# Shift, scale and gate of a norm from two dense products, on eight cores

### What is the reference?

```python
ada = jax.nn.silu(c) @ W_ada + b_ada
shift_msa, scale_msa, gate_msa, shift_mlp, scale_mlp, gate_mlp = jnp.split(ada, 6, axis=-1)
h = layernorm(x) * (1.0 + scale_msa) + shift_msa
x = x + gate_msa * attention(h, W_qkv, b_qkv, W_proj, b_proj)
h = layernorm(x) * (1.0 + scale_mlp) + shift_mlp
x = x + gate_mlp * (gelu(h @ W_fc1 + b_fc1) @ W_fc2 + b_fc2)
```

### What was edited?

For all norms but the first (layer 0, norm 0), "mods" and the gate become one step, "ada". Two products of 432 columns, with `sB` as the stationary operand, give shift, scale and gate as rows on all partitions. ScalarE copies the shift and scale rows to `mod_rows` and the gate to `gate`. GpSimd multiplies the rows with the identity, and VectorE sums each product along its free axis, which leaves the columns. The gate of layer 0's attention keeps its own step.

Further: the first fill of `v_unit` goes from VectorE to GpSimd; the scaling of gains goes from behind the last split of layer 0's keys to the first "share"; the moves of layer 0's query tiles 2 and 3 (`rows_q` on SP) are put behind the move of the maxima of tile 1; the scheduler takes layer 1's product as possible from 60 us and layer 2's from 100 us; and most values of `HEAD_START`, which set the priorities, are others, so that the order on every engine is new.

```diff
@@ -152,14 +152,14 @@
-    "mods": (("PE", 2.0), ("DVE", 0.6)), "gate": (("PE", 0.55), ("ACT", 0.3)),
+    "mods": (("PE", 2.0), ("DVE", 0.6)), "gate": (("PE", 0.55), ("ACT", 0.3)), "ada": (("PE", 1.5), ("ACT", 0.8), ("POOL", 1.5), ("DVE", 0.85)),
-    "rows_q": (("PE", 0.3), ("ACT", 0.6), ("SP", 2.4)), "rows_k": (("PE", 0.3), ("DVE", 0.45), ("SP", 2.4)),
+    "rows_q": (("PE", 0.3), ("ACT", 0.6), ("SP", 3.0)), "rows_k": (("PE", 0.3), ("DVE", 0.45), ("SP", 2.4)),
...
 INPUTS_AT = {("var", 0, 0, 0): 4.5, ("mods", 0, 0): 5.5, ("qkv", 0, 0): 6.5, ("var", 0, 1, 0): 8.4, ("var", 0, 2, 0): 8.4,
-             ("var", 0, 3, 0): 8.4, ("mods", 0, 1): 12.0, ("gate", 0, 0): 12.0, ("gate", 0, 1): 12.0}
+             ("var", 0, 3, 0): 8.4, ("ada", 0, 1): 12.0, ("gate", 0, 0): 12.0, ("ada", 1, 0): 60.0, ("ada", 2, 0): 100.0}
...
@@ -203,7 +203,17 @@
 }
 FREES = {"fc2": "DVEB", "fc1_b": "WIDE"}
 IN_TURN = {"max": "DVE", "max_early": "DVE", "max_late": "DVE", "rows_k": "DVE", "turn_k": "DVE", "spread_d": "DVE",
-           "exp": "ACT", "rows_q": "ACT", "spread_a": "ACT", "qkv": "ACT", "qkv_side": "ACT", "var": "POOL", "head_var": "POOL", "head_rstd_q": "POOL"}
+           "exp": "ACT", "rows_q": "ACT", "spread_a": "ACT", "qkv": "ACT", "qkv_side": "ACT", "var": "POOL", "head_var": "POOL", "head_rstd_q": "POOL", "ada": "POOL"}
+
+
+def mods_made(l, i):
+
+    return ("ada" if l or i else "mods", l, i)
+
+
+def gate_made(l, i):
+
+    return ("ada" if l or i else "gate", l, i), "ACT"
 
 
 def weighted(t, part, l):
...
@@ -308,19 +318,22 @@
             last_fc2 = put(("fc2", *s), (("fc2_a", *s), "PE"))
             if e:
                 also((("fc2_a", *s), "PE"), (("fc2", l, t, e - 1), "DVE"))
-        return put(("add", l, t), last_fc2, last(("gate", l, 1)))
+        return put(("add", l, t), last_fc2, gate_made(l, 1))
 
     start = ("turn_k", 0, NT - 1)
-    put(("load", LAST), *[(("fc2", 0, t, 0), "PE") for t in range(NT)], *[(("mods", 0, i), "PE") for i in range(2)],
-        *[(("gate", 0, g), "PE") for g in range(2)])
+    put(("load", LAST), *[(("fc2", 0, t, 0), "PE") for t in range(NT)], (("mods", 0, 0), "PE"), (("gate", 0, 0), "PE"), (("ada", 0, 1), "PE"))
     for l in range(LAYERS):
         ready = ("load", LAST) if l == LAST else start
-        for i in range(2):
-            put(("mods", l, i), following("mods", last(("mods", l, i))), last(ready) if l or i else None)
-        for g in range(2):
-            put(("gate", l, g), following("gates", last(("gate", l, g))), last(ready))
+        if l == 0:
+            put(("mods", 0, 0))
+            put(("gate", 0, 0), last(ready))
+        for i in range(2) if l else [1]:
+            put(("ada", l, i), following("ada", last(("ada", l, i))), last(ready))
     for t in range(NT):
         chain_pre(0, t, None)
+    also((("ada", RMS, 0), "DVE"), (("share", 0, 0), "DVE"))
+    for t in range(PARTED[0], NT):
+        also((("rows_q", 0, t), "SP"), last(("max_rows", 0, PARTED[0] - 1, SOON, NH2 - 1)))
     for l in range(LAYERS):
         tiles = range(query_tiles(l))
         for t, part in [(t, SOON) for t in tiles if t < PARTED[l]] + [(t, LATE) for t in tiles]:
...
@@ -871,6 +891,13 @@
                     take(ACT_BANK, act_read, *step)
                     two(ps[:, ACTB, 0:C], sB[:, 0], sB[0:ONE + 1, 1], ada[l][:, cols],
                         ada_tail[l][:, cols]).then_inc(gates_psum, 1)
+                if kind == "ada":
+                    pe.wait_ge(silu_ready, 2)
+                    pe.wait_ge(ada_in[l], 48)
+                    cols = slice(ADA[2 * step[2]] * C, (GATES[step[2]] + 1) * C)
+                    take(ACT_BANK, act_read, *step)
+                    two(ps[:, ACTB, 0:3 * C], sB[:, 0], sB[0:ONE + 1, 1], ada[l][:, cols],
+                        ada_tail[l][:, cols]).then_inc(ada_psum, 1)
                 if kind in ("max", "max_early", "max_late"):
                     t = step[2]
                     part, first_head, count = scored_heads(step)
...
@@ -1047,6 +1074,15 @@
                 if kind == "gate":
                     act.wait_ge(gates_psum, no(*step) + 1)
                     act.activation(gate[:, l, step[2]], ps[:, ACTB, 0:C],
+                                   ACT.Copy).then_inc(act_read, 1)
+                if kind == "ada":
+                    n, i = no(*step), step[2]
+                    act.wait_ge(ada_psum, n + 1)
+                    if n:
+                        act.wait_ge(mods_picked, n)
+                    act.activation(mod_rows[:].rearrange("p s c -> p (s c)"), ps[:, ACTB, 0:2 * C],
+                                   ACT.Copy).then_inc(mods_copied, 1)
+                    act.activation(gate[:, l, i], ps[:, ACTB, 2 * C:3 * C],
                                    ACT.Tanh if l == RMS else ACT.Copy).then_inc(act_read, 1)
                 if kind == "max_rows":
                     t, part, hh = step[2:]
...
@@ -1182,10 +1221,8 @@
             def flat_lower(t0, t1):
                 return q_rows[CLEAR:P, t0:t1].rearrange("p t h q -> p (t h q)").bitcast(F32)
 
-            def units():
-
-                link(dve.memset(v_unit[0][:], 0.0))
-                dve.memset(v_unit[0][:, :, :, HD:HD + 1], 1.0).then_inc(units_made, 1)
+            def broadcast_silu():
+
                 dve.wait_ge(silu_ready, 1)
                 dve.tensor_copy(sB[:], sT[:].unsqueeze(2).broadcast_to([P, 2, P])).then_inc(silu_ready, 1)
 
...
@@ -1238,8 +1275,17 @@
                                               ps[0:TAIL, DVEB, P + shift:P + scale + 1]), *step)
                     for m, r in ((mod, P), (mod_tail, TAIL)):
                         last = dve.tensor_scalar(m[0:r, l, scale:scale + 1], m[0:r, l, scale:scale + 1], 1.0,
+                                                 1.0, ALU.add, ALU.mult)
+                    last.then_inc(mods_ready, 1)
+                if kind == "ada":
+                    g, n = step[2], no(*step)
+                    scale = 2 * g + 1
+                    dve.wait_ge(mods_picked, n + 1)
+                    for m, r, picks in ((mod, P, mod_picks[:]), (mod_tail, TAIL, mod_tail_picks[0:TAIL])):
+                        link(dve.tensor_reduce(m[0:r, l, 2 * g:scale + 1], picks, AX.X, ALU.add))
+                        last = dve.tensor_scalar(m[0:r, l, scale:scale + 1], m[0:r, l, scale:scale + 1], 1.0,
                                                  one_gain[0:r, g:g + 1] if l == RMS else 1.0, ALU.add, ALU.mult)
-                    last.then_inc(mods_ready, 1)
+                    last.then_inc(mods_summed, 1)
                 if kind in ("max", "max_early", "max_late"):
                     n = use(MAX_BANKS, *step)
                     t = step[2]
...
@@ -1262,6 +1308,8 @@
                 if kind == "share":
 
                     t, n = step[2], no(*step)
+                    if step == ("share", 0, 0):
+                        scale_gains()
                     dve.wait_ge(max_split, last_split)
                     link(dve.tensor_tensor(taken[:].rearrange("p s (n h) -> p s n h", n=NH2), mx_parts[:, t, :, :, 0:HALF],
                                            mx_parts[:, t, :, :, HALF:2 * HALF], ALU.add))
...
@@ -1313,7 +1361,7 @@
                         link(dve.bn_aggr(mv[:, after], st[:, after]))
                         dve.tensor_scalar(v, v, LN_EPS, None, ALU.add).then_inc(var_ready, 1)
                     if step == ("var", 0, 0, 0):
-                        units()
+                        broadcast_silu()
                 if kind == "xn":
                     t, after = step[2:]
                     x = xa[:] if after else X[:, t]
...
@@ -1326,8 +1374,6 @@
                         dve.tensor_scalar(xn[:, after], x, r, None, ALU.mult).then_inc(x_normed, 1)
                     else:
                         dve.tensor_scalar(xn[:, after], x, m[:, 0:1], r, ALU.subtract, ALU.mult).then_inc(x_normed, 1)
-                if step == ("split_k", 0, NT - 1):
-                    scale_gains()
                 if kind == "logits":
 
                     n = no(*step)
...
@@ -1484,6 +1530,18 @@
                     n, after = no(*step), step[3]
                     pool.wait_ge(var_ready, n + 1)
                     signal(pool.tensor_tensor(rstd[:, after], mv[:, after, 1:2], half[:], ALU.pow), rstd_ready, n + 1)
+                    if step == ("var", 0, 0, 0):
+                        link(pool.memset(v_unit[0][:], 0.0))
+                        signal(pool.memset(v_unit[0][:, :, :, HD:HD + 1], 1.0), units_made, 1)
+                if kind == "ada":
+                    n = no(*step)
+                    pool.wait_ge(mods_copied, n + 1)
+                    if n:
+                        pool.wait_ge(mods_summed, n)
+                    for r, picks, c0 in ((P, mod_picks[:], 0), (TAIL, mod_tail_picks[0:TAIL], P)):
+                        last = pool.tensor_tensor(picks, mod_rows[0:r, :, c0:c0 + r],
+                                                  ident[0:r, 0:r].unsqueeze(1).broadcast_to([r, 2, r]), ALU.mult)
```

(36 more changed lines are left out.)

### Where does the old version spend its time?

One profiled execution on the slowest core, in us unless ns is written; L12 is line 12 of the kernel. 1 busy time (PEld: TensorE's weight loads), 2 busy tenths in 40 slices (PEclk: granted clock), 3 DMA queues, 4 the chain that ended last, 5 costly groups with the idle time before them and its releaser, 6 DMA issues.

```text
span 467.1 us, 11437 instructions; the slowest of 8 cores (457.5 to 467.1 us)
## 1 busy us (share of the span) xinstructions
PE 406.6 (87%) x4346; PEld 302.3 (65%) x4346; DVE 313.6 (67%) x853; ACT 257.7 (55%) x609; POOL 87.1 (19%) x110
## 2 busy tenths in 40 slices
PE   7887999999978699989997799987899988797865
PEld 4645666777855466657675575767678886684534
DVE  7572788677468667877734778876867566666631
ACT  6542676666734363646775466735577655443631
POOL 2470000000685440000021100000000522202000
PEclk9965799999998897999999999998999999997997
DMA  6131041060021601000011211000000011110000
GB/s 159 39 109 43 2 136 38 2 236 6 8 82 32 184 10 31 3 2 2 2 30 46 64 41 32 2 2 1 2 1 2 2 30 30 30 31 0 2 1 6
DMA packets 11787, 17.29 MB, mean 37 GB/s; under 512 B 2060, under 2 KB 10553, under 8 KB 11586
## 3 DMA queue, kind: packets, MB, share of 16 engines
q1 hardware_dynamic: 11735, 16.58, 12.1%
HBM read 8.64 MB, written 0.07 MB: 19 GB/s over the span
## 4 chain that ended last, share of the span: by engine, by line
PE 57%; DVE 15%; ACT 9%; issue 7%; DMA 4%; POOL 4%; SPq 2%; ACTq 0%; DVEq 0%; POOLq 0%
PE ps L846 9%; PE ps L921 9%; PE ps L847 9%; PE ps L884 9%; PE ps L904 8%; PE ps L984 7%; DVE mx L1250 3%; POOL hrstd L1491 3%; ACT probs L1065 3%; DMA q_rows<-mx_moving 3%; DVE hid L1367 3%; PE ps L827 2%; DMA k_rows<-k_flat 1%; PE ps L842 1%; ACT hT_tail L1089 1%
## 5 line engine op out<-in xcount | busy, mean ns | idle before, releaser
L1250 DVE TENSOR_REDUCE mx<-ps 128x2 f32<-128x512 f32 (+3 forms) x212 | 136.5, 674 | 44.1 <-PE ps L884 43.0
L1065 ACT ACTIVATE probs<-ps 128x512 f32<-128x512 f32 x208 | 114.5, 590 | 42.9 <-PE ps L904 42.0
L884 PE MATMUL ps<-k_rows,q_rows 128*128 128x256 bf16 (+4 forms) x320 | 80.4, 330 | 7.6 <-DVE mx L1250 4.0
L904 PE MATMUL ps<-q_rows,k_rows 128*128 128x128 bf16 x832 | 76.7, 231 | 7.1 <-DMA q_rows<-mx_moving 4.1
L904 PEld LDWEIGHTS ps<-q_rows,k_rows 128*128 128x128 bf16 x832 | 58.2, 104 | 26.9 <-ACT probs L1065 10.5
L1486 POOL TENSOR_TENSOR rstd<-mv,half 128x1 f32<-128x1 f32 x29 | 16.0, 551 | 297.3 <-DVE mv L1314 229.6
L921 PE MATMUL ps<-probs,v_unit 128*32 128x128 f32 x1664 | 63.2, 281 | 0.3
L1367 DVE SCALAR_TENSOR_TENSOR hid<-hid,hid_x 128x640 f32<-128x640 f32 x50 | 41.0, 826 | 26.1 <-ACT hid L1117 21.1
L846 PE MATMUL ps<-hT,main 128*128 128x128 f32 x250 | 50.4, 284 | 2.9 <-ACT hT_tail L1089 2.1
L921 PEld LDWEIGHTS ps<-probs,v_unit 128*32 128x32 f32 x1664 | 41.2, 110 | 12.7 <-issue 5.8
L847 PE MATMUL ps<-hT_tail,tail 128*128 128x128 f32 x250 | 48.9, 278 | 0.0
(11 more groups left out here) (170 smaller groups left out, 539.9 us busy)
## 6 DMA issues: line engine op xcount, KB each, us to landing
q_rows<-q_flat SPq DMA_DIRECT2D x39, 108.0 KB
k_rows<-k_flat SPq DMA_DIRECT2D x30, 108.0 KB
main<-in_main SPq DMA_DIRECT2D x1, 2666.0 KB, 11.3
main<-in_main SPq DMA_DIRECT2D x3, 720.0 KB, 6.9
ada<-in_ada SPq DMA_DIRECT2D x3, 432.0 KB
main<-in_main SPq DMA_DIRECT2D x4, 216.0 KB
q_rows<-mx_moving SPq DMA_DIRECT2D x40, 4.0 KB
ada<-in_ada SPq DMA_DIRECT2D x1, 288.0 KB
```

The source lines that it names most:

```text
L884: last = pe.matmul(bank[:, i * width:(i + 1) * width], q_rows[0:rows, t, first_head + i], k_rows[l % 2][0:rows, kts[0]:kts[-1] + 1, first_ ...
L904: last = pe.matmul(bank[:, i * P:(i + 1) * P], k_rows[l % 2][:, kt, g * G + i], q_rows[:, t, g * G + i], start=True, stop=True)
L1065: act.activation(flat(probs[:, n % RING]), ps[:, KEYB + bank % 2], ACT.Exp).then_inc(key_read, 1)
L1250: dve.tensor_reduce(mx[:, t, part, first_head:first_head + count], scores, AX.X, ALU.max).then_inc(max_read, 1)
```

### What were the times without the change?

| what | value |
|---|---|
| time, median of 3 runs | 470.32 us (466.84 to 471.53) |
| the profiled execution's own time | 468.86 us |
| its span, slowest core (core 5) | 467.1 us |
| spans of the cores | 457.5 to 467.1 us |
| granted TensorE clock, mean of a core | 0.935 to 0.957 |
| busy share PE, DVE, ACT, POOL | 87%, 67%, 55%, 19% |
| chain that ended last, by engine | PE 57%, DVE 15%, ACT 9%, issue 7%, DMA 4%, POOL 4%, SPq 2% |

### What did the forecast say?

It took TensorE as busiest, 87% of the span, with PE work 57% of the chain of waits and a mixed start. 470.3 - 4.5 (products) - 3.3 (wait) - 1.0 (fill, gains) = 461.5 us, range 453 to 471 us.

### Faster or slower?

The kernel now needs 3.2% less time.

| | kernel before | changed kernel |
|---|---|---|
| time, median | 469.84 us (466.84 to 471.53, 4 runs) | 454.49 us (453.14 to 455.13, 4 runs) |
| ratio | | 0.9676, 95% interval 0.9621 to 0.9731 |
| span, mean of the 8 cores | 462.4 us | 448.6 us |
| granted clock, mean of the 8 cores | 0.947 | 0.975 |
| clock loss, mean of the 8 cores | 24.6 us | 11.4 us |

The changed kernel is 15.3 us faster. Spans and clocks are those of the profiled execution. The clock loss of a core is its span times (1 - its mean granted clock): two microseconds at the clock's lower level count as one. It is not yet a cost, since TensorE is not always what the kernel waits for.

The account below looks back on a forecast made before the run.

Parts of the forecast that it names:

- The work of the products: PE, seven of eight norms: 20.6 us of products removed, 9.6 us added; 4.5 us of the difference reaches the end.
- The 11 us: PE work left over after 20.6 us removed and 9.6 us added, called an estimate; only 4.5 us counted.
- The wait for the load: PE stands 3.30 us at 41.26 us before layer 1's gate product; later product, earlier load should remove 3.3 us.
- The fill and the gains: At the start, v_unit's fill moved to GpSimd and later scaling of gains give about 1 us.
- The forecast's rival: GpSimd picks delay head norms' powers; 20 us half-clock stretch moves or grows: about 476 us; slower by over 1% 0.16.

### Why was the prediction right on the side and too small?

The forecast was 461.5 us, 8.8 us off the kernel before: 4.5 us for fewer PE products, 3.3 us for a wait at 41 us for a load, 1.0 us for moving a fill to GpSimd and the scaling of gains to later. Measured were 454.49 us, 15.3 us less. The side was right; the step that failed is that the sum held PE work and waits alone. The half-speed clock stood in the forecast as a risk that could eat the gain, never as something the change gives back, and the new priorities had no term at all.

**The main cause.** The gain needs the merged products and the new order together: with the new priorities and the other mends but the old products the kernel took 468.70 us, no less than the kernel before, and with the merged products and all mends but the old priorities 460.22 us. The largest single part of what this buys is TensorE's clock, about 9 of the 13.8 us of mean span by the estimate below. The clock loss (span times one minus the mean granted clock, mean of the cores) fell from 24.6 to 11.4 us, while the mean span fell from 462.4 to 448.6 us. That the kind of product matters was shown by adding the old ones back: with the eight one-column products put ahead of each dense pair of the changed kernel, in the same order, the kernel took 476.19 us and lost 23.7 us of clock; with the dense pair made twice, which is about as much PE time, it took 464.81 us and lost 12.1 us.

What a microsecond of that loss costs is an estimate. Between these two kernels it is 0.67 us of mean span (468.0 less 460.2 us, for 11.6 us of loss). It can also be read from the cores of one program, which run the same instructions and differ in the clock. The cores of the kernel before:

```profile
core 0: 458.5 us, clock 0.954
core 1: 466.2 us, clock 0.939
core 2: 459.0 us, clock 0.954
core 3: 466.6 us, clock 0.935
core 4: 461.6 us, clock 0.954
core 5: 467.1 us, clock 0.935
core 6: 457.5 us, clock 0.957
core 7: 463.0 us, clock 0.947
```

And of the changed kernel:

```profile
core 0: 451.1 us, clock 0.967
core 1: 447.6 us, clock 0.978
core 2: 449.7 us, clock 0.975
core 3: 448.8 us, clock 0.976
core 4: 445.6 us, clock 0.981
core 5: 449.6 us, clock 0.975
core 6: 450.9 us, clock 0.967
core 7: 445.6 us, clock 0.978
```

Core 5 before lost 30.4 us (467.1 x 0.065) and core 6 lost 19.7 us (457.5 x 0.043), and they lie 9.6 us apart. A line through the eight cores has a slope of 0.84 us of span for a microsecond lost before, and 0.82 after; in the six kernels of the experiments it is 0.51 to 0.80. By 0.67 the 13.2 us less of loss are worth about 9 of the 13.8 us of mean span, and by the ends of these slopes 7 to 11. The parts overlap and don't add up: the work of the products (about 5 us) and the wait (3 us) stand beside it.

Nor is all of the loss due to the strings. Of the 13.2 us, 8.5 lie between 24 and 60 us (9.8 before, 1.3 after), and there the clock of the kernel before fell at 27.7 to 33.5 us, ahead of the first of the removed strings at 36 us. TensorE had been busy for 2.18 of the 3.70 us before the fall on core 5. The windows of core 5 of the kernel before (us, busy us of PE, PEld, DVE, ACT and POOL, granted clock, DMA share, GB/s):

```profile
24.00:27.70 3.70, 2.18 (x14) 0.99 (x12) 3.53 (x10) 2.35 (x7) 2.32 (x4) 1.00 0.47 135
27.70:31.00 3.30, 2.72 (x15) 1.61 (x15) 2.93 (x6) 0.69 (x2) 3.13 (x4) 0.51 0.25 71
86.80:89.20 2.40, 2.40 (x27) 2.13 (x26) 2.22 (x4) 2.01 (x6) 0.00 (x0) 1.00 0.01 3
89.20:95.00 5.80, 5.74 (x72) 4.30 (x71) 4.82 (x15) 3.06 (x6) 0.00 (x0) 1.00 0.00 1
```

The last two windows hold a string of one-column products (from 87.38 us) and what came behind it, at 1.00. With the wait at 41 us mended alone the loss from 24 to 60 us was 2.8 us, with the products merged alone 3.0 us. Another 4.7 us of the 13.2 lie between 145 and 200 us (6.4 before, 1.7 after), and there the strings bear on it: the clock fell on all eight cores at the string at 176 us, and the four kernels with one-column products in all norms lost 5.5 to 8.1 us there, the four without 1.7 to 3.8.

The Trainium skill says, in "TensorE: Matmul & The Clock Gate", section "What's actually happening", that a gate passes half or all of the clock's pulses by how busy TensorE has been recently. The two levels agree with the traces here, which hold no other value than 0.5 and 1.0. The share of time that the profile calls busy does not tell the level alone, though: with the extra columns PE was busy for 1.66 of 1.70 us in one-column products, and the 3.30 us behind them ran at 0.54.

**The work of the products, 4.5 us.** The forecast took 20.6 us of old products against 9.6 us of new ones and let 4.5 of the 11 us reach the end. The 11 us were too many. It counted 14 instructions of 432 columns where the trace has 28, two for each product, and they were busy for 14.3 us (7.2 + 7.1). Busy sums are rough too, since they count overlapping instructions twice and those at half clock at double length. By the time that TensorE is held it is less still: on core 5 of the kernel before, at full clock, a set of one-column products holds PE from 87.38 us, and the next operation starts at 89.10 us; a gate holds it for 0.83 us (127.12 to 127.95). The dense pair of the changed kernel holds it for 1.79 us (124.65 to 126.44), so a norm saves 0.76 us and seven save about 5 us. With the merge alone the kernel took 464.22 us, 4.9 us less. That this is close to 4.5 us is luck: its clock loss fell by 9.8 us, and at the last tile of layer 1 it was 10.9 us ahead, but it gave 5.2 us back on the way to tile 0 of layer 2 (68.9 us against 63.7; the changed kernel takes 62.9). With the new priorities in place the same merge was worth 14.2 us (468.70 to 454.49 us).

**The wait for the load, 3.3 us.** Right in size. With the wait alone mended the kernel took 465.32 us, 3.0 us less by the ratio. The clock was better at the start (0.91 in place of 0.50 from 30 to 50 us, and 6.7 us less of loss over the run), but this gave nothing on top of the wait: the lead of 5.8 us at tile 0 of layer 0 (mean of the cores) was 2.9 us at its last tile.

**The fill and the gains, 1.0 us.** The fill's half was about nothing. The first transposition starts at 9.30 us in both kernels (core 0 of both; 9.30 and 9.21 us on core 5), because the norm's last operation on VectorE, 0.34 us long before, took 1.92 us beside the fill on GpSimd (last section). The gains' half was not taken apart. Merge, load wait, fill and gains together, with the old priorities, gave 460.22 us, 7.6 us less by the ratio against 8.8 us in the forecast.

**The missing term: the new priorities.** Put on top of that, they took the kernel from 460.22 to 454.49 us, 5.7 us by the medians and 1.6% or 7.6 us by the ratios. The clock loss is 3 to 4 us less (15.5 to 11.4 in the profiled executions, 14.4 to 11.6 over all four of each), and the stretch from layer 1's first finished tile to its last shrank from 58.0 to 49.6 us on core 0. A part lies between the last tile of layer 1 and tile 0 of layer 2: the kernel before takes 63.7 us for it and the changed one 62.9, while each of the four kernels with only a part of the change takes 66.4 to 68.9 us. With the merge alone this is order and not clock, since its clock loss there is 2.1 us against 2.6 in the kernel before. They are worth this only with the merged products: priorities, fill, gains and early moves with the old products took 468.70 us, no faster than the kernel before, and lost as much clock (24.5 us). Whether the old products would do better with priorities set for them was not tried. Which of the priorities does it, and how much of their gain is the clock and how much the order, was not taken apart.

**The forecast's rival**, that the stretch at half clock moves or grows and the kernel takes 476 us, did not come: GpSimd got only 9.4 us more of work (87.1 to 96.5 us busy), and the stretch of 24 us at 0.50 on core 5 became one of about 3 us.

### What carries over to other kernels?

Price TensorE's work by its kind too: many weight loads with one moving column behind each cost the time they take and can cost what runs behind them at half clock (behind 36 of 56 such strings here, and 2 of 56 dense ones); a dense product that computes more, and leaves the picking to idle engines, can be the cheaper one. Work out the clock loss of every core and every stage before the sum, and plot span against it: where equal programs differ along that line, the clock is a term of the sum and not a risk at its edge. Don't book a microsecond of loss as one of time: here it was worth 0.5 to 0.8 us by most measures, and nothing in the first stage when the wait alone was mended. Set priorities anew after such a change, and judge the two together, for each alone may show a third of the gain or none.

### What did the runs show of the hardware that was not expected?

VectorE's scaling of the first tile took 0.34 us in the kernel before. In the changed kernel it started at 7.33 us, 0.02 us ahead of GpSimd's fill of `v_unit`, and ended 0.10 us behind it. The timeline of the changed kernel, core 0:

```profile
7.33 1.92 DVE L1376 TENSOR_SCALAR xn<-X,mv,rstd 128x144 f32<-128x144 f32 x1 [0.55 <-POOL rstd L1532]
7.35 1.80 POOL L1534 MEMSET v_unit<- 128x2048 f32 x1
...
9.30 0.18 PEld L862 LDWEIGHTS ps<-ident,xn 128*128 128x128 f32 x1 [2.15 <-DVE xn L1376]
```

The kernel before, core 5, fills on VectorE itself:

```profile
6.87 1.76 DVE L1187 MEMSET v_unit<- 128x2048 f32 x1 [0.38 <-issue]
...
8.90 0.34 DVE L1328 TENSOR_SCALAR xn<-X,mv,rstd 128x144 f32<-128x144 f32 x1
...
9.30 0.18 PEld L842 LDWEIGHTS ps<-ident,xn 128*128 128x128 f32 x1 [0.82 <-DVE xn L1328]
```

So 1.76 us taken from VectorE came back as 1.58 us of waiting in its next operation. The Trainium skill says, in "SBUF — State Buffer", section "SBUF: two separate sides", that GpSimd and VectorE share a pair of ports as an exclusive lock, which an operation of VectorE takes in a two-port mode and the one that starts first holds for its whole instruction. The trace agrees with the lock: 1.92 us for a 0.34 us operation, which ends just behind the 1.80 us fill. Whether this operation ran in a two-port mode the trace does not show, and by its records VectorE had started first, so 0.02 us between two starts does not tell who held the ports.

Also new was that the clock can fall with hardly any idle time of TensorE before it. With the extra one-column products, core 5, a string of them starts at 69.9 us, PE is busy for 6.85 of the 7 us from 66 to 73 us, and the clock falls at 72.7 us:

```profile
66.00:70.00 4.00, 3.85 (x57) 2.63 (x54) 3.06 (x11) 2.80 (x8) 0.00 (x0) 1.00 0.02 4
70.00:73.00 3.00, 3.00 (x20) 1.99 (x19) 1.75 (x6) 0.00 (x0) 0.56 (x1) 0.95 0.01 1
73.00:79.00 6.00, 6.00 (x36) 3.07 (x35) 2.67 (x4) 3.43 (x8) 0.92 (x2) 0.50 0.01 1
```
